# Pooling of the latent rows moved: 4 + 48 + 12 pairs of tiles instead of 12 + 48 + 4

## The edit

Four pairs instead of twelve stand behind the projections of slot 0. Slots 1 to 3 take 16 each as before, but pairs 4 to 51. Slot 4 takes pairs 52 to 63 at its steps 0 to 11. The copy of `ps_pool` and `latents()` move from steps 7 and 8 of slot 4 to steps 15 and 16. In GpSimd's program the loads of the ring are regrouped in the same way around the loads of the next chunk of tokens.

```diff
@@ gpsimd_p0
-            for j in range(0 if c == 0 else 16 * c + RN, min(64, 16 * c + 16 + RN)):
+            for j in range(0 if c == 0 else 16 * c - 8 + RN, 64 if c == 3 else 16 * c + 8 + RN):
                 if j >= RN:
                     e.wait_ge(pool_mm, j - RN + 1)
@@ tensor_p0
                 if slot == 0:
                     e.wait_ge(k.s_gec, GEC_ALL)
                     e.wait_ge(bd_zero, 1)
-                    for j in range(12):
+                    for j in range(4):
                         pool_pair(j)
                 elif slot < 4 and i % 2 == 1 and i < 32:
-                    pool_pair(12 + 16 * (slot - 1) + i // 2)
-                elif slot == 4 and i < 4:
-                    pool_pair(60 + i)
-                if slot == 4 and i == 8:
+                    pool_pair(4 + 16 * (slot - 1) + i // 2)
+                elif slot == 4 and i < 12:
+                    pool_pair(52 + i)
+                if slot == 4 and i == 16:
                     latents()
@@ vector_p0
-                if slot == 4 and i == 7:
+                if slot == 4 and i == 15:
                     e.wait_ge(pool_mm, 64)
...
-                if slot == 4 and i == 8:
+                if slot == 4 and i == 16:
```

## The program it belongs to

```python
# B, S, D = 1, 16384, 1024
qkv = x @ qkv_w + qkv_b
local = _local_attention(q, k, v)             # blocks of 256, window 128
pooled = x.reshape(B, 64, 256, D).mean(axis=2)
rkv = pooled @ rkv_w + rkv_b                  # keys and values of the 64 latents
lat_out = softmax(rq @ rk.T / 8, masked) @ rv
mixed = gate * local + (1 - gate) * (lat_out @ rout_w + rout_b)
x = layernorm(x + mixed @ out_w + out_b)
x = layernorm(x + moe(x))
```

## Where the time went without the edit

| | before |
|---|---|
| time, median of 3 | 1510.21 us (1508.95 to 1510.26) |
| profiled execution: its time | 1508.5 us |
| its span (slowest core, core 4) | 1506.9 us |
| spans of the cores | 1469.0 to 1506.9 us |
| busy PE / DVE / ACT / GpSimd | 76% / 51% / 37% / 18% of the span |
| mean granted TensorE clock, core 4 | 0.893 |

### Profiler output for the unedited kernel

How to read it: one execution, slowest core, us unless ns; L and a number is a source line. 1 busy time by engine, 2 the same in 40 slices (tenths; PEclk the granted TensorE clock), 3 DMA queues, 4 the chain that set the end, 5 groups by cost and what they waited for, 6 DMA issues and landing times. The chain is left out here.

```text
span 1506.9 us, 23659 instructions; the slowest of 8 cores (1469.0 to 1506.9 us)
## 1 busy us (share of the span) xinstructions
PE 1139.8 (76%) x6506; PEld 538.5 (36%) x6631; DVE 763.3 (51%) x1683; ACT 560.0 (37%) x1271; POOL 271.9 (18%) x305
## 2 busy tenths in 40 slices
PE   5656889889864464695878899985999996587772
PEld 2322434444432121232334344443555553233320
DVE  4223756767676426365374356522333332257677
ACT  2203535556464232342635211123555553211212
POOL 3011101111100102111011202021222221065400
PEclk9787999999997676797999899997999998899987
DMA  9999998978602999457578799769677779989995
GB/s 149 162 108 155 122 103 136 111 144 116 98 31 55 198 168 190 103 135 148 125 154 175 145 163 212 150 172 302 211 242 235 236 232 174 302 273 330 323 330 209
DMA packets 139818, 268.56 MB, mean 178 GB/s; under 512 B 23648, under 2 KB 77664, under 8 KB 138672
## 3 DMA queue, kind: packets, MB, share of 16 engines
q0 software_dynamic: 61584, 141.30, 54.1%
q1 hardware_dynamic: 78112, 125.74, 27.8%
HBM read 275.90 MB, written 91.75 MB: 244 GB/s over the span
## 5 line engine op out<-in xcount | busy, mean ns | idle before, releaser
L469 ACT ACTIVATE p_b<-ps_sc,mn_sb 128x256 bf16<-128x256 f32 x256 | 119.0, 470 | 161.3 <-DVE mn_sb L562 161.3
L1470 PE MATMUL ps<-wxs,xT 128*128 x610 | 152.3, 391 | 6.7 <-DMA wxs<-wb_sp 4.0
L1542 PE MATMUL ps<-sdw,hsr 128*128 128x512 bf16 x502 | 123.7, 406 | 39.3 <-DVE y1r L1812 37.3
L1316 POOL DMA_INDIRECT xr<-y1b_sp,tok x79 | 74.9, 947 | 282.0 <-PE tr L1479 216.2
L562 DVE TENSOR_REDUCE mn_sb<-ps_sc 128x2 f32<-128x512 f32 x128 | 87.8, 687 | 74.6 <-PE ps_sc L350 72.9
L285 PE MATMUL ps_pr<-xfm,qkvw 128*128 128x512 bf16 x498 | 120.1, 389 | 7.1 <-DMA qkvw<-qkv_w 5.1
L1790 DVE TENSOR_TENSOR h<-sg,ps 128x256 bf16<-128x256 bf16 x79 | 33.3, 421 | 167.0 <-ACT sg L1566 167.0
L1470 PE MATMUL ps<-wxs,hT 128*128 x304 | 84.3, 394 | 36.4 <-DVE yb L1804 32.3
L1817 DVE SCALAR_TENSOR_TENSOR y1r<-cg,wk,y1r 128x1024 f32<-128x1024 f32 x64 | 82.2, 1284 | 39.2 <-DMA cg<-ys_sp,slotu 35.0
L231 POOL DMA_DIRECT2D ring<-x_all x64 | 45.0, 705 | 313.3 <-PE ps_pool L278 299.1
L1542 PEld LDWEIGHTS ps<-sdw,hsr 128*128 128x128 bf16 x512 | 52.1, 104 | 111.2 <-issue 61.2
(11 more groups left out here) (228 smaller groups left out, 1913.2 us busy)
## 6 DMA issues: line engine op xcount, KB each, us to landing
ys_sp<-yb SPq DMA_DIRECT2D x79, 512.0 KB, 3.5
ring<-x_all POOLq DMA_DIRECT2D x64, 512.0 KB, 10.6
wb_sp<-wx_in POOLq DMA_DIRECT2D x16, 768.0 KB, 11.0
wxs<-wx_in POOLq DMA_DIRECT2D x12, 768.0 KB, 41.7
xres<-x_own SPq DMA_DIRECT2D x16, 512.0 KB, 11.1
y_sp<-y1f SPq DMA_DIRECT2D x16, 512.0 KB, 4.0
hsr<-hs_sp SPq DMA_DIRECT2D x16, 512.0 KB, 14.4
y1r<-y_sp SPq DMA_DIRECT2D x16, 512.0 KB, 11.5
```

The lines of the kernel that those rows point to most:

```text
L469: a = e.activation(out=p_b[:, G % 2, hh * 256:(hh + 1) * 256], in_=ps_sc[G % 2][:, hh * 256:(hh + 1) * 256], func=AF.Exp, bias=mn_sb[:, G ...
L1316: e.indirect_dma_start(out=xr[i % 3][:], out_offset=None, in_=d["y1b_sp"], in_offset=bass.IndirectOffsetOnAxis(ap=tok[:, i:i + 1], axis=0) ...
L1470: m = e.matmul(out, x, wxs[at // 512][:, bass.DynSlice(off, 512)], start=start, stop=stop)
L1542: m = e.matmul(psd[T % 2][nh][:], hsr[:, T % 4, c, :], sdw[:, c, nh * 512:(nh + 1) * 512], start=(c == 0), stop=(c == 15))
```

## A guess before measuring

In-order TensorE was taken to be paced by the pooling in two places of the first block, behind the first projections and in the last chunk: 1510.2 - 28.7 + 14 + 2 = 1497.5; predicted 1497 us, between 1489 and 1506.

## On the chip

Change in run time: -0.78%.

| | before | after |
|---|---|---|
| time, median | 1510.78 us | 1500.82 us |
| ratio after / before, 95% interval | | 0.9922 (0.9897 to 0.9946) |
| span of the profiled execution (core 4 in both) | 1506.9 us | 1500.0 us |
| last values of the first block, core 4 / mean of 8 cores | 474.7 / 466.8 us | 464.0 / 457.7 us |

The account below looks back on a forecast made before the run.

Parts of the forecast that it names:

- The pace of the loads: Behind the first projections each later pair waits for its transfer, one per 3.4 us; the same pace was assumed in the last chunk.
- The gain in front: Eight pairs leave the stretch behind the first projections; step 1's pair moves from 132.22 to 103.55, 28.7 us gained.
- The time behind the first pair of the first attention: After pair 4 at step 1, a pair is wanted every 5 to 6 us and lands every 3.4, so nothing waits.
- The price in the last slot: Twelve steps in a row want pairs, eight not prefetched; last lands at 444 instead of step 11 at 430: 14 us back.
- 2 for the clock: Last chunk: 2 us added for a slower clock in and after the waits for pairs.
- The strongest way to the other side: Waits halve TensorE's clock for the last chunk's 24 remaining steps, some 0.6 us more each; 1513 us; slower given 0.06.

## Review

### Why the prediction was right

The main cause is a trade of two waits for the same ring of four buffers. Behind the first projections TensorE had nothing but the pooling, and stood still for eight loads, 25.8 us in the mean of the cores. Beside the last chunk's attention eight loads cost a little over half of what the front gained, since the steps of the attention fill part of the time between them. With the front's part of the change alone (the last eight pairs left out of the pooling) the kernel took 0.9820 of the time before, and its first block ended 24 to 28 us earlier; with the back's part alone (eight pairs loaded and pooled a second time) it took 1.0114, and the last slot grew by 15.0 us. The two add up to 0.66% less; the whole change measured 0.9922, 0.78% or some 12 us less. The forecast was 1497 us, 13 less than 1510.

The mechanism held on both sides, and the price came out almost to the microsecond. That the forecast of 13 lies so near the timed 12 is in part luck: in the profiled executions the end of the first block moved by 9.1 us in the mean of the cores, because the gain in front was put 3.6 us too large (28.7 forecast, 25.1 left at the end of slot 3).

- The pace of the loads. The forecast read 3.4 us per pair from the stage in front and took it over to the last slot. It held: with the back part alone, pairs 5 to 12 of that slot stood at 407.07 to 431.00 on core 4, 3.4 us apart; in the kernel after they came 2.9 us apart there (398.82 to 419.10), and 2.9 to 3.4 us over the cores.
- The gain in front. Forecast: step 1 of the first attention moves from 132.22 to 103.55, 28.7 us earlier. Measured: 104.18 on that core, 28.0; 26.9 in the mean of the cores. Right, a little large.
- The time behind the first pair of the first attention. Forecast: "nothing waits" there any more. True of the loads needed next, but not of the clock. Behind the 4.97 us for which TensorE stood still at step 1 its granted clock was 0.51 from 104.1 to 110.1 us, and the next two steps took 7.8 us instead of 5.0; in the mean of the cores they took 6.5. By the end of slot 3 the gain has shrunk by 1.9 us in the mean, most of it by these 1.5. This term was missing from the sum; it is small. Later loads did make TensorE wait now and then (3.94 us at 172.26 on core 4), but as much in the kernel before: 1.4 us in the mean of the cores in both.
- The price in the last slot. Forecast: the last pair comes 14 us late, and 2 for the clock, 16 in all. Measured: the slot takes 82.4 instead of 66.5 us, 15.9. The last of the twelve pairs stood 32.9 us after the first in the mean of the cores (forecast: 444 - 412.1 = 31.9); with the eight loads left out it was 19.0 on core 4 (forecast: 18). The parts were sized less well than the sum. With the loads left out and all else kept, the slot took 68.1 us, so 14.3 are the loads, and 1.6 the pairs' own matmuls and the latents' later place, which the forecast had taken as free. Of the 14.3, TensorE stood still for 10.6 (mean of the cores; 10.0 on core 4); the other 3.7 are left for the slower clock, which is a difference and was not measured by itself.
- The strongest way to the other side, the clock falling by half for the rest of the last chunk. The clock did fall, to 0.70 over steps 0 to 11 and to 0.51 from 398 to 414 us, but it did not stay there: 0.92 from step 12 on. The page "TensorE: Matmul & The Clock Gate" of the Trainium skill (Part 1) says that the engine has two levels, 1.2 and 2.4 GHz, and that activity releases the throttle. The trace agrees: the granted clock was 0.51 behind the wait at 104.18 and four pooling matmuls lasted 0.62 us there; at 111.96, with no wait between, they lasted 0.40 us.
- What shows that waits, and not work, are the price: with the same twelve pairs at every second step instead of at every step, TensorE never waited for the ring in the last slot, the slot took 69.3 us and the kernel 0.9852 of the time before. That is as good as leaving the loads out (0.9855). Most of the price was paid without need: 13.1 of the 15.9 us come from asking for a pair every 1.6 us where one lands every 3.4.

The block's end moved by 9.1 us in the mean of the cores, by 10.7 on the slowest, and the timed ratio stands for 12 (8 to 16). The difference lies within the interval, and within the scatter of the later blocks from one execution to the next; it was not followed further.

### What to carry to other kernels

When background work is fed from a small ring, compare two paces: how often the place in the program asks for a buffer, and how often one lands. A place that asks faster than that turns the transfer into a wait of the in-order engine, wherever it stands; here, half as often over twice the steps cost 2.8 us of the last slot instead of 15.9. A gain at the start and a price at the end can be measured one by one, by moving the work out without putting it back and by putting it back without having moved it out.

### What the runs showed of the hardware

- A pair (128x2x1024, float32 read and bf16 written, 512 KB in the ring) comes every 3.2 to 3.4 us in front, over the cores of the kernel before, and every 2.9 to 3.4 us in the last slot of the kernel after, with the DMA engines 0.96 busy there; the shortest single landing was 5.0 to 5.4 us on the cores of all six kernels. What sets this pace was not tested. The page "DMA: Bandwidth & Descriptors" of the Trainium skill ("Anatomy of one DMA") gives a fixed part of about 2.0 us and 436 KB per us beyond it; for the 1 MB that is read this would be an estimate of 4.4 us alone and 2.4 us in a row. The traces are slower on both counts, and they decide.
- What TensorE's clock lost by the wait for pair 4 in the four kernels with the shorter front: on core 4 nothing after a wait of 3.21 us (the front alone: pair 5 stood 5.0 us later, as without a wait) and 2.8 us after 4.97 us (the kernel after: 7.8 us later, at a granted clock of 0.51). The length of the wait does not decide it alone: 2.96 us cost nothing on core 0 of the kernel after, and 2.88 us cost 1.7 us on its core 2. Nor does the pooling right behind the wait tell: on core 7 of that kernel it lasted 0.40 us after 4.74 us, and the two steps still took 6.6 us. The waits of 4.2 to 6.0 us, eighteen of them, cost between 1.4 and 2.9 us each.
- Where TensorE does not wait for them, the transfers to the ring slow the last slot little: with the twelve pairs at every second step and all loads the slot took 69.3 us, with pairs at every step and the last eight loads left out 68.1.
